# Gated cross-attention and routed experts: last keys weighed per pair of units in 32 by 32 tiles, logits turned, stack rows interleaved, new orders

## The chip, the cores and the metric

One program on one core of a Trainium2 chip. The metric is the device time of an execution in microseconds (us), as the median of a few runs. TensorE (PE; PEld is its weight load), VectorE (DVE), ScalarE (ACT), GpSimd (POOL) and SyncE (SP, which only issues DMAs here) run their own instruction streams and wait for each other through semaphores.

## What is computed

x is 4 x 1024 x 256, the context 4 x 154 x 256, 16 heads of 16 columns, 8 experts, all fp32.

```python
x = x + tanh(g_xattn) * attention(layernorm(x), ctx)      # q, k, v, o: 256 x 256; softmax over 154 keys, scale 1/4
h = layernorm(x)
logits = h @ router_w.T + router_b                        # 8 experts
weights, top1 = max(softmax(logits)), argmax(softmax(logits))
y = (h @ expert_w[top1].T + expert_b[top1]) * weights     # one expert per token
out = x + tanh(g_ffn) * y
```

## The kernel before

Everything is laid out by hand: five tables (PE_STEPS, ACT_STEPS, DVE_STEPS, POOL_STEPS, SP_STEPS) give each named step its place in the engine's order, and the string BANKS gives each TensorE step one of eight PSUM banks. A TensorE step that takes a bank waits for the reader of what stood in it.

Attention runs over 4 batches x 2 halves of 512 queries x 2 groups of 8 heads (`pr`) x 2 sets of four heads (`par`): 32 units, numbered g, of four heads each; units 2u and 2u+1 are a pair.

- rough, maxima: bf16 products of queries and keys (L637), whose maxima over keys (DVE, L976) shift the softmax. max_turn turns them, and max_load puts them as a row of qstack.
- The exact score is one bf16 matmul over 97 rows: query and key are split in bf16 parts, and six products of parts (PARTS) are stacked as 6 x 16 rows of kstack and qstack, with the maximum in row 96. kstack_load (L466) and qstack_load (L474) build the stacks, six DMAs of 16 partitions each, on SP's queue.
- score: per unit four matmuls over the first 128 keys (L660), one per head, and a group of four narrow ones (L664) for the last 26 keys (padded to 32) of each head, head j in PSUM rows 32j to 32j+31.
- exp (ACT, L804) makes probs, five blocks of 512 columns per unit: four heads, and the last keys of all four in the fifth.
- weigh, one step per unit: four fp32 matmuls with 32-column stationary `vals` (L676), one per head, each to its own 32 PSUM rows of one bank, then one 128 x 128 matmul (L678) that adds the last keys of the four heads through `vrem`, a block-diagonal stationary. An fp32 matmul leaves two records in the trace. A column of ones in vals and vrem gives the softmax denominators.
- pv_copy (ACT, L811) empties the bank. den_load, recip, rec_store, rec_load and norm gather the denominators of a pair by DMA, invert them, bring them back through DRAM and scale (attnT). merge puts the two units of a pair together.
- project (L690), residual, stats2 (DVE), pow2 (POOL, L1224: the power -1/2 of a half's variance), apply2, x2_turn (L699, transposes), x2_copy, logits (L710: per 128 tokens the tokens stationary and the router weights, 8 columns, moving), route, route_w, row_store (the normalised rows to DRAM).
- The eight halves are two groups of four. When a group's halves are routed, rank (L722), place, inv_a, inv (L735) and inv_b (DVE, L1135) turn the choices into row numbers, `ids`, of 23 tiles of 128 tokens, sorted by expert. Per tile POOL gathers rows (gather, L1238), TensorE turns them (s_turn, L749) and applies the expert (expert, L762 and L764; both steps handle two tiles), DVE combines (L1144) and POOL scatters (out_scatter, L1247). Gathers and scatters are POOL's indirect DMAs; eight row buffers form a ring, so gather m waits until scatter m-8 has landed.

The numbers of the gather of group 0 are needed from step inv_b 0 on, while TensorE is still in the attention of the last batch.

## Time and profile before

| | us |
|---|---|
| three runs | 454.53, 458.96, 459.4 (median 458.96) |
| the profiled execution | 455.19 |
| its span, first to last instruction | 453.2 |

| engine | busy us | share of the span |
|---|---|---|
| PE | 354.1 | 78% |
| DVE | 267.2 | 59% |
| ACT | 172.4 | 38% |
| POOL | 156.9 | 35% |

Busy times of pipelined matmuls overlap, so the price of a group on TensorE is best read from its start to the start of the next group. Idle time of an engine is put down to what came last of the things it waited for. Of the chain that ended last, DMAs have 35% of the span, TensorE 23%, time in which nothing visible was waited for 14%, DVE 11%.

### The profile page before, as it was taken

Reading aid. Unit: us, or ns where it says so; the run is one execution under the profiler, and the core shown is the slowest. Engines: PE = TensorE matmul, PEld = TensorE weight load, DVE = VectorE, ACT = ScalarE, POOL = GpSimd, SP = SyncE. Lnnn points to the kernel's source line nnn. Section 1 sums busy time; section 2 is a strip of 40 time slices with the busy share of each in tenths; the row PEclk is TensorE's granted clock in tenths of the full one; section 3 lists DMA queues with packets and bytes.
Section 4 is the critical chain, followed back from the end, with each engine's and each line's share of the span. In section 5 each row is a group of like instructions: output and inputs, shape, how many; then the busy total and the mean of one; then the engine's idle time right before and its main releaser. Section 6 shows DMA issues by size and latency. Waiting matters only on the chain.

```text
span 453.2 us, 6462 instructions
## 1 busy us (share of the span) xinstructions
PE 354.1 (78%) x1766; PEld 200.6 (44%) x1766; DVE 267.2 (59%) x739; ACT 172.4 (38%) x372; POOL 156.9 (35%) x177
## 2 busy tenths in 40 slices
PE   2887879979999989899587986989767755675580
PEld 2763324433456344364143543526656544454360
DVE  3759978939958989565465938554463634111120
ACT  2362156735666465555326154663201010111110
POOL 8902024111321021002002000007455757777772
PEclk9699689998998999899969896999997859786876
DMA  5776977892793953986993993436663642324420
GB/s 165 241 245 94 109 110 76 99 162 57 106 125 97 113 144 88 127 133 148 155 111 57 108 158 86 130 111 167 159 163 102 172 134 79 98 86 125 123 79 27
DMA packets 48413, 55.13 MB, mean 122 GB/s; under 512 B 10740, under 2 KB 38134, under 8 KB 48380
## 3 DMA queue, kind: packets, MB, share of 16 engines
q1 hardware_dynamic: 42492, 42.11, 53.5%
q0 software_dynamic: 5888, 12.62, 9.5%
q8 instruction: 16, 0.26, 0.3%
q14 instruction: 17, 0.14, 0.1%
HBM read 28.46 MB, written 14.70 MB: 95 GB/s over the span
## 4 chain that ended last, share of the span: by engine, by line
DMA 35%; PE 23%; issue 14%; DVE 11%; SPq 8%; POOL 5%; ACT 2%; POOLq 0%; DVEq 0%; ACTq 0%
DMA den_pack<-pv 16%; DMA out<-xs,ids 6%; DVE mx L976 5%; DMA rec_row<-rec_rows 4%; PE bank L762 3%; DMA xs<-token_rows,ids 3%; DMA rec_rows<-rec_pack 3%; PE bank L678 3%; PE bank L676 3%; SPq L474 3%; PE bank L637 3%; POOL xs L1238 2%; PE bank L627 2%; POOL out L1247 2%; PE bank L660 2%
## 5 line engine op out<-in xcount | busy, mean ns | idle before, releaser
L976 DVE TENSOR_REDUCE mx<-bank 128x3 f32<-128x462 f32 (+1 forms) x192 | 98.4, 577 | 5.0 <-PE bank L637 4.6
L804 ACT ACTIVATE probs<-bank 128x512 f32<-128x512 f32 x160 | 84.5, 600 | 32.0 <-PE bank L660 29.0
L762 PE MATMUL bank<-ewT,xsT 128*128 x184 | 57.3, 447 | 7.7 <-ACT xsT L904 7.7
L637 PE MATMUL bank<-kblock,qp 128*128 128x462 bf16 (+1 forms) x192 | 52.0, 369 | 12.5 <-DVE mx L976 11.0
L1219 POOL TENSOR_TENSOR qp<-rq,qp 128x512 bf16<-128x512 f32 x16 | 18.4, 1155 | 116.9 <-ACT qp L870 116.9
L1238 POOL DMA_INDIRECT xs<-token_rows,ids x46 | 47.4, 1030 | 28.1 <-DMA out<-xs,ids 15.3
L1144 DVE SCALAR_TENSOR_TENSOR xs<-bank,xs 128x256 f32<-128x256 f32 x46 | 20.0, 477 | 62.7 <-PE bank L764 62.6
L1247 POOL DMA_INDIRECT out<-xs,ids x46 | 46.3, 1008 | 17.6 <-issue 11.2
L904 ACT COPY xsT<-bank 128x512 f32<-128x512 f32 (+1 forms) x24 | 13.6, 569 | 95.1 <-PE bank L749 95.1
L762 PEld LDWEIGHTS bank<-ewT,xsT 128*128 128x128 f32 x184 | 38.0, 229 | 18.3 <-issue 11.9
L660 PE MATMUL bank<-qstack,kstack 97*128 97x512 bf16 x128 | 42.0, 392 | 4.8 <-DVE mx L976 2.9
L749 PE MATMUL bank<-ident,xs 128*128 128x128 f32 x92 | 18.5, 336 | 31.8 <-DMA xs<-token_rows,ids 23.3
L637 PEld LDWEIGHTS bank<-kblock,qp 128*128 128x128 bf16 x192 | 20.0, 104 | 44.3 <-issue 37.2
L678 PE MATMUL bank<-probs,vrem 128*128 128x512 f32 x64 | 36.8, 658 | 0.0
L676 PE MATMUL bank<-probs,vals 128*32 128x512 f32 x256 | 35.7, 631 | 0.6 <-ACT probs L804 0.4
L811 ACT COPY pv<-bank 128x512 f32<-128x512 f32 x32 | 18.8, 587 | 42.5 <-PE bank L678 35.6
L1224 POOL TENSOR_TENSOR rs<-ve,neg_half 128x4 f32<-128x4 f32 x8 | 8.1, 1016 | 73.1 <-DVE ve L930 73.1
L690 PE MATMUL bank<-wT,attnT 128*128 128x256 f32 x128 | 32.7, 402 | 0.6 <-DVE attnT L1030 0.6
L627 PE MATMUL bank<-xnT,wT 128*128 128x512 f32 x64 | 31.8, 627 | 0.0
L749 PEld LDWEIGHTS bank<-ident,xs 128*128 128x128 f32 x92 | 12.8, 172 | 37.9 <-issue 24.4
L690 PEld LDWEIGHTS bank<-wT,attnT 128*128 128x128 f32 x128 | 25.6, 203 | 6.3 <-issue 1.5
L1030 DVE TENSOR_TENSOR attnT<-pv,rec_row 128x512 f32<-128x512 f32 x16 | 10.9, 682 | 27.5 <-DMA rec_row<-rec_rows 17.7
(146 smaller groups left out, 459.1 us busy)
## 6 DMA issues: line engine op xcount, KB each, us to landing
qstack<-qp SPq DMA_DIRECT2D x48, 256.0 KB, 9.8
token_rows<-shared_b SPq DMA_DIRECT2D x8, 1026.0 KB, 8.2
xn<-in_x SPq DMA_DIRECT2D x8, 512.0 KB, 9.2
shared_b<-in_x SPq DMA_DIRECT2D x8, 512.0 KB, 5.1
rec_row<-rec_rows SPq DMA_DIRECT2D x16, 256.0 KB
xs<-in_L_ffn_expert_w SPq DMA_DIRECT2D x2, 1024.0 KB, 8.2
pv<-pv SPq DMA_DIRECT2D x64, 32.0 KB, 2.6
kstack<-kp SPq DMA_DIRECT2D x24, 80.0 KB, 7.3
```

The lines of the kernel that those rows point to most:

```text
L627: mm = pe.matmul(F[:, :], wT[:, 2, kc, c * P:(c + 1) * P], xnT[:, kc, part(hf)], start=kc == 0, stop=kc == C - 1)
L637: pe.matmul(F[:, 0:(hi - lo) * KV], qp[0][:, c, t * P:(t + 1) * P], kblock[:, c, lo:hi, :], start=True, stop=True).then_inc(made["rough"], 1)
L660: mm = pe.matmul(F[:, :], kstack[:, b % 2, slot(h0 + k), 0:P], qstack[:, slot(h0 + k), part(hf)], start=True, stop=True)
L676: pe.matmul(F[32 * j:32 * j + 32, :], vals[:, b % 2, pr, par, j, :], probs[:, g % 2, j, :], start=True, stop=False, skip_group_check=True)
L678: pe.matmul(F[:, :], vrem[:, b % 2, pr, par, :, :], probs[:, g % 2, 4, :], start=False, stop=True, skip_group_check=True).then_inc(made["w ...
L690: mm = pe.matmul(F[:, i * D:(i + 1) * D], attnT[:, pr, t * P:(t + 1) * P], wT[:, 3, pr, :], start=pr == 0, stop=pr == 1)
L749: mm = pe.transpose(F[:, (q * C + c) * P:(q * C + c + 1) * P], xs[:, (TILE0[g] + lo + q) % RING, c * P:(c + 1) * P], ident[:, :])
L762: pe.matmul(F[:, q * D:(q + 1) * D], xsT[:, j % 2, q, kc * P:(kc + 1) * P], ewT[:, bass.ds(e, 1), kc, :], start=kc == 0, stop=False)
L804: act.activation(probs[:, g % 2, k, :], F[:, :], ACT.Exp, scale=SCALE).then_inc(probs_done, 1)
L976: dve.tensor_reduce(mx[:, t, :].rearrange("p (h c) -> p h c", c=C)[:, lo:hi, c], F[:, 0:(hi - lo) * KV].rearrange("p (h k) -> p h k", k=KV ...
L1238: pool.indirect_dma_start(out=xs[:, r, 0:ROW], out_offset=None, in_=rows[g], in_offset=bass.IndirectOffsetOnAxis(ap=ids[:, g % 2, i:i + 1] ...
L1247: pool.indirect_dma_start(out=out_rows, out_offset=bass.IndirectOffsetOnAxis(ap=ids[:, g % 2, i:i + 1], axis=0), in_=xs[:, r, D:2 * D], in ...
```

## The change

Six edits:

1. weigh has only the four vals matmuls. A new TensorE step, weigh_rest, adds the last keys of both units of a pair: eight matmuls with 32 rows and 32 columns each. `vrem` shrinks to the 32 x 32 blocks. So that the eight occupy different places of the array, the last-keys score of head j of an odd unit goes to row group (j + 1) % 4 (`rest_at`).
2. exp of the fifth block and pv_copy wait for weigh_rest instead of weigh; the vals matmuls wait for four blocks instead of five.
3. logits: the router weights, padded with zeros to 32 columns, are stationary, 128 tokens move, and the four token tiles of a half go to four column groups. A copy (lgT_copy, ACT) and one 128 x 128 transpose (lg_turn, PE) turn the result; route reads that.
4. kstack and qstack rows are interleaved: row 6d + i holds part i of column d, so each of the six DMAs writes 16 partitions that are 6 apart, not 16 neighbours.
5. rwT is cleared on POOL at the start and filled after that.
6. All five tables and BANKS are new.

```diff
-        rwT = sb("rwT", [P, C, E])
+        rwT = sb("rwT", [P, C, 32])
-        vrem = sb("vrem", [P, 2, 2, 2, 4, 32])
+        vrem = sb("vrem", [P, 2, 2, 2, 32])
+        lgT = sb("lgT", [P, P])
+        def rest_at(par, j):
+            return (j + par) % 4 * 32
...
-                        sp.dma_start(kstack[i * HD:(i + 1) * HD, n % 2], kp[k][:, :, :]).then_inc(kstack_in, 16)
+                        sp.dma_start(kstack[i:MROW:NP, n % 2], kp[k][:, :, :]).then_inc(kstack_in, 16)
...
-                        sp.dma_start(qstack[i * HD:(i + 1) * HD, :, part(hf)],
+                        sp.dma_start(qstack[i:MROW:NP, :, part(hf)],
...
-                            mm = pe.matmul(F[32 * j:32 * j + 32, :], kstack[:, b % 2, slot(h0 + j), P:KVP],
+                            at = rest_at(par, j)
+                            mm = pe.matmul(F[at:at + 32, :], kstack[:, b % 2, slot(h0 + j), P:KVP],
...
-                    pe.wait_ge(probs_done, 5 * g + 5)
+                    pe.wait_ge(probs_done, 5 * g + 4)
                     F = begin("weigh", g)
...
-                    pe.matmul(F[:, :], vrem[:, b % 2, pr, par, :, :], probs[:, g % 2, 4, :],
-                              start=False, stop=True, skip_group_check=True).then_inc(made["weigh"], 1)
+                    mm.then_inc(made["weigh"], 1)
+                q = pe_at.get(("weigh_rest", step))
+                if q is not None:
+                    b, pr = 2 * q // NU, UNITS[2 * q % NU][1]
+                    pe.wait_ge(probs_done, 5 * (2 * q + 1) + 5)
+                    for j in range(4):
+                        for par in range(2):
+                            at = rest_at(par, j)
+                            mm = pe.matmul(bank[bank_of["weigh", 2 * q + par]][32 * j:32 * j + 32, :],
+                                           vrem[at:at + 32, b % 2, pr, par, :], probs[at:at + 32, par, 4, :],
+                                           start=False, stop=True, skip_group_check=True)
+                    mm.then_inc(made["weigh_rest"], 1)
...
-                    for t in range(TH):
-                        for kc in range(C):
-                            mm = pe.matmul(F[:, t * E:(t + 1) * E], x2T[:, kc, t * P:(t + 1) * P], rwT[:, kc, :],
-                                           start=kc == 0, stop=kc == C - 1)
+                    for kc in range(C):
+                        for t in range(TH):
+                            mm = pe.matmul(F[32 * t:32 * t + 32, 0:P], rwT[:, kc, :], x2T[:, kc, t * P:(t + 1) * P],
+                                           start=kc == 0, stop=kc == C - 1, skip_group_check=True)
                     mm.then_inc(made["logits"], 1)
+                n = pe_at.get(("lg_turn", step))
+                if n is not None:
+                    pe.wait_ge(lgT_done, n + 1)
+                    pe.transpose(begin("lg_turn", n)[:, 0:P], lgT[:, :], ident[:, :]).then_inc(made["lg_turn"], 1)
...
-                    if g >= 2:
+                    if g >= 2 and k < 4:
                         act.wait_ge(made["weigh"], g - 1)
+                    elif g >= 2:
+                        act.wait_ge(made["weigh_rest"], g // 2)
...
-                    F = made_in("weigh", g)
+                    act.wait_ge(made["weigh_rest"], u + 1)
+                    F = bank[bank_of["weigh", g]]
                     act.copy(pv[:, u % 2, par, :], F[:, :]).then_inc(pv_out, 1)
```

The first place is the first units on TensorE (L660/L664 scores, L676 vals, L678 vrem, L637 rough). Before:

```order
L660 MATMUL bank<-qstack,kstack 128x512
L664 MATMUL bank<-qstack,kstack 32x512 x4
L660 MATMUL bank<-qstack,kstack 128x512 x3
L676 MATMUL bank<-probs,vals 32x512 x4
L678 MATMUL bank<-probs,vrem 128x512
L637 MATMUL bank<-kblock,qp 128x462
L637 MATMUL bank<-kblock,qp 128x308
L637 MATMUL bank<-kblock,qp 128x462 x2
L660 MATMUL bank<-qstack,kstack 128x512
L664 MATMUL bank<-qstack,kstack 32x512 x4
L660 MATMUL bank<-qstack,kstack 128x512
```

In the changed kernel the same statements are L669, L674, L686, L696 (vrem) and L646:

```order
L686 MATMUL bank<-probs,vals 32x512 x4
L646 MATMUL bank<-kblock,qp 128x308
L646 MATMUL bank<-kblock,qp 128x462 x2
L646 MATMUL bank<-kblock,qp 128x308
L696 MATMUL bank<-probs,vrem 32x512 x8
L669 MATMUL bank<-qstack,kstack 128x512 x3
L636 MATMUL bank<-xnT,wT 128x512 x2
```

The vrem matmul no longer follows each vals group; eight small ones follow the second vals group of a pair, with rough matmuls between.

The second place is POOL around its last powers: gathers (xs<-token_rows), scatters (out<-xs) and the powers of the last variances (rs<-ve). Before:

```order
L1247 DMA out<-xs,ids 4096x256 x2
L1238 DMA xs<-token_rows,ids 128x513 x2
L1224 TENSOR_TENSOR rs<-ve,neg_half 128x4
L1247 DMA out<-xs,ids 4096x256 x2
L1238 DMA xs<-token_rows,ids 128x513 x2
L1247 DMA out<-xs,ids 4096x256 x3
L1238 DMA xs<-token_rows,ids 128x513 x3
L1247 DMA out<-xs,ids 4096x256 x3
L1238 DMA xs<-token_rows,ids 128x513 x3
```

and now:

```order
L1282 DMA out<-xs,ids 4096x256 x2
L1273 DMA xs<-token_rows,ids 128x513
L1259 TENSOR_TENSOR rs<-ve,neg_half 128x4
L1282 DMA out<-xs,ids 4096x256 x2
L1273 DMA xs<-token_rows,ids 128x513 x3
L1282 DMA out<-xs,ids 4096x256 x2
L1273 DMA xs<-token_rows,ids 128x513 x2
L1282 DMA out<-xs,ids 4096x256 x8
L1273 DMA xs<-token_rows,ids 128x513 x8
```

The last power stands behind 18 gathers and 11 scatters, where it stood behind 14 and 6, and the last eight scatters of group 0 end ahead of the first gather of group 1.

The third place is TensorE around inv 1 (token_of, in_place), the last inverse matmul of group 0. Before:

```order
L660 MATMUL bank<-qstack,kstack 128x512 x3
L676 MATMUL bank<-probs,vals 32x512 x4
L678 MATMUL bank<-probs,vrem 128x512
L664 MATMUL bank<-qstack,kstack 32x512 x4
L660 MATMUL bank<-qstack,kstack 128x512 x2
L735 MATMUL bank<-token_of,in_place 128x46 x8
L660 MATMUL bank<-qstack,kstack 128x512 x2
L676 MATMUL bank<-probs,vals 32x512 x4
L678 MATMUL bank<-probs,vrem 128x512
```

and now:

```order
L674 MATMUL bank<-qstack,kstack 32x512 x4
L669 MATMUL bank<-qstack,kstack 128x512 x2
L696 MATMUL bank<-probs,vrem 32x512 x8
L653 MATMUL bank<-ident,mx 16x128 x4
L669 MATMUL bank<-qstack,kstack 128x512 x2
L674 MATMUL bank<-qstack,kstack 32x512 x4
L759 MATMUL bank<-token_of,in_place 128x46 x8
L710 MATMUL bank<-wT,attnT 128x256 x4
L686 MATMUL bank<-probs,vals 32x512 x4
L669 MATMUL bank<-qstack,kstack 128x512 x3
L710 MATMUL bank<-wT,attnT 128x256 x4
```

It stood among the scores and last units of the final batch; now rough (L646) and max_turn (L653) steps of that batch come shortly ahead of it, and two project steps (L710) after it.

How much of each step stands ahead of three steps on TensorE:

| ahead of | kernel | rough | score | weigh | weigh_rest | project | logits | expert (pairs) |
|---|---|---|---|---|---|---|---|---|
| inv 1, the last inverse matmul of group 0 | before | 192 | 152 | 29 | | 12 | 5 | 0 |
| | now | 192 | 135 | 26 | 13 | 10 | 5 | 0 |
| project 15, the last project step | before | 192 | 160 | 32 | | 15 | 7 | 3 |
| | now | 192 | 160 | 32 | 16 | 15 | 7 | 6 |
| rank 1, the first step of group 1's sorting | before | 192 | 160 | 32 | | 16 | 8 | 7 |
| | now | 192 | 160 | 32 | 16 | 16 | 8 | 10 |

## Rows read from the trace of the kernel before

**Rows 1.** Cores: span and mean granted TensorE clock.

```profile
core 0: 453.2 us, clock 0.893
```

**Rows 2.** Windows: busy time of each engine in stretches of the run.

```profile
core 0: us, PE busy (x) PEld busy (x) DVE busy (x) ACT busy (x) POOL busy (x), PEclk, DMA share, GB/s
0.00:60.00 60.00, 40.49 (x178) 25.43 (x179) 44.68 (x108) 21.17 (x65) 26.79 (x57) 0.88 0.75 168
60.00:310.00 250.00, 222.48 (x1146) 106.40 (x1145) 176.69 (x488) 133.99 (x276) 37.75 (x30) 0.94 0.73 112
...
345.00:453.00 108.00, 65.63 (x312) 49.52 (x310) 29.27 (x86) 11.33 (x21) 74.49 (x74) 0.78 0.35 103
```

**Rows 3.** Timeline, TensorE: start, us, instructions, idle before and its releaser.

```profile
227.75 0.55 PE L637 MATMUL bank<-kblock,qp 128*128 128x462 bf16 x1 [5.41 <-DVE mx L976]
```

**Rows 4.** Timeline of the tail, several engines.

```profile
298.08 0.36 PE L735 MATMUL bank<-token_of,in_place 128*128 128x46 bf16 x8
304.83 0.18 DVE L1135 TENSOR_SCALAR ids<-own_room 128x23 int32<-128x23 f32 x1
305.93 1.52 POOL L1238 DMA_INDIRECT xs<-token_rows,ids  x1 [3.96 <-DVE ids L1135]
336.69 0.17 DVE L930 TENSOR_SCALAR ve<-mv 128x4 f32<-128x4 f32 x1
345.68 1.05 POOL L1224 TENSOR_TENSOR rs<-ve,neg_half 128x4 f32<-128x4 f32 x1
377.80 0.44 DVE L1135 TENSOR_SCALAR ids<-own_room 128x23 int32<-128x23 f32 x1
381.10 1.04 POOL L1238 DMA_INDIRECT xs<-token_rows,ids  x1 [0.30 <-DMA out<-xs,ids]
444.39 0.98 POOL L1247 DMA_INDIRECT out<-xs,ids  x1 [0.30 <-issue]
```

**Rows 5.** Timeline, TensorE, 304.7 to 318.9 us.

```profile
304.74 0.81 PE L660 MATMUL bank<-qstack,kstack 97*128 97x512 bf16 x3
305.48 1.07 PE L676 MATMUL bank<-probs,vals 128*32 128x512 f32 x8
306.47 1.13 PE L678 MATMUL bank<-probs,vrem 128*128 128x512 f32 x2
307.44 1.85 PE L710 MATMUL bank<-rwT,x2T 128*128 128x8 f32 x16
309.21 0.40 PE L664 MATMUL bank<-qstack,kstack 97*32 97x512 bf16 x4
309.54 1.99 PE L690 MATMUL bank<-wT,attnT 128*128 128x256 f32 x8
...
313.43 1.89 PE L690 MATMUL bank<-wT,attnT 128*128 128x256 f32 x8
315.15 1.21 PE L749 MATMUL bank<-ident,xs 128*128 128x128 f32 x8
...
317.90 1.03 PE L762 MATMUL bank<-ewT,xsT 128*128 x4
...
318.88 1.03 PE L762 MATMUL bank<-ewT,xsT 128*128 x4
```

**Rows 6.** Costliest groups of instructions, ScalarE: a 128 x 128 copy.

```profile
L841 ACT COPY vals<-bank 128x128 f32<-128x128 f32 x8 | 1.7, 274 | 3.9 <-PE bank L608 3.9
```

**Rows 7.** Windows, with DMA share and GB/s last: x load, then stack loads.

```profile
27.00:33.00 6.00, 5.46 (x32) 4.07 (x32) 1.79 (x5) 4.50 (x15) 0.00 (x0) 1.00 0.96 309
44.00:56.00 12.00, 9.30 (x35) 4.09 (x36) 12.00 (x25) 1.66 (x3) 0.00 (x0) 0.72 1.15 110
226.00:237.00 11.00, 9.25 (x34) 4.65 (x34) 7.04 (x14) 2.16 (x4) 0.00 (x0) 0.69 1.15 110
```

**Rows 8.** Timeline: the first qstack load, the first maxima row, the first scores.

```profile
40.90 4.16 SPq L474 DMA_DIRECT2D qstack<-qp  x6
54.26 0.58 SPq L482 DMA_DIRECT2D qstack<-nmT  x1
59.21 0.66 PE L660 MATMUL bank<-qstack,kstack 97*128 97x512 bf16 x2 [2.70 <-DVE mx L976]
```

More of the change, by code:

```diff
@@ L38 @@
-    "score": (68, 69, 71, 78, 79, 80, 81, 82, 88, 89, 90, 93, 94, 95, 106, 107, 108, 109, 110, 111, 117, 118, 119,
[7 rows of a table removed]
-    "weigh": (83, 96, 112, 120, 151, 159, 177, 192, 204, 205, 239, 249, 272, 282, 301, 310, 311, 326, 346, 356, 374,
-        384, 411, 413, 432, 442, 450, 451, 463, 470, 478, 482),
-    "project": (185, 209, 265, 292, 305, 317, 366, 388, 423, 428, 455, 459, 481, 483, 494, 495),
-    "x2_turn": (220, 221, 312, 313, 328, 329, 399, 401, 440, 441, 473, 474, 490, 491, 501, 502),
-    "logits": (227, 318, 335, 406, 443, 479, 493, 504),
@@ L51 @@
-    "rank": (436, 507),
-    "inv": (447, 467, 512, 515),
-    "s_turn": (484, 485, 488, 489, 497, 498, 503, 506, 509, 511, 514, 517, 519, 520, 523, 524, 527, 529, 530, 533,
-        535, 536, 539, 540),
-    "expert": (486, 487, 492, 496, 499, 500, 505, 508, 510, 513, 516, 518, 521, 522, 525, 526, 528, 531, 532, 534,
-        537, 538, 541, 542),
+    "ctx_turn": (5, 12, 17, 199),
+    "ew_turn": (6, 7, 8, 10, 14, 19, 20, 21),
+    "keys": (9, 15, 101, 207),
+    "values": (11, 13, 197, 297),
@@ new lines @@
+    "weigh_rest": (96, 126, 158, 193, 218, 240, 273, 293, 326, 356, 395, 419, 458, 476, 495, 512),
+    "project": (208, 212, 265, 272, 277, 283, 334, 346, 408, 413, 464, 469, 508, 511, 523, 524),
+    "x2_turn": (243, 244, 284, 285, 298, 299, 361, 362, 435, 436, 486, 487, 517, 518, 528, 529),
+    "logits": (252, 287, 304, 369, 442, 492, 520, 531),
+    "lg_turn": (257, 291, 307, 378, 447, 494, 522, 533),
+    "rank": (401, 536),
+    "inv": (427, 463, 541, 542),
+    "s_turn": (473, 485, 491, 499, 500, 515, 521, 526, 530, 534, 537, 538, 543, 545, 546, 548, 551, 553, 555, 557,
+        559, 561, 563, 565),
@@ L57 @@
+    "expert": (480, 503, 513, 514, 516, 519, 525, 527, 532, 535, 539, 540, 544, 547, 549, 550, 552, 554, 556, 558,
+        560, 562, 564, 566),
 }
@@ L328, in gated_block @@
                 ("w_turn", "wo_turn", "rw_turn", "ew_turn", "ctx_turn", "keys", "values", "x_turn", "query", "rough",
-                 "max_turn", "score", "weigh", "project", "x2_turn", "logits", "rank", "inv", "s_turn", "expert")}
+                 "max_turn", "score", "weigh", "weigh_rest", "project", "x2_turn", "logits", "lg_turn", "rank", "inv", "s_turn", "expert")}
         weight_in = [sem(f"weight_in{i}") for i in range(4)]
@@ L403, in gated_block @@
                     "x_turn": xnT_done, "query": rq_done, "rough": mx_done, "max_turn": nmT_done, "score": probs_done,
-                    "weigh": pv_out, "project": x1_done, "x2_turn": x2T_done, "logits": lg_done, "rank": pos_done,
+                    "weigh": pv_out, "weigh_rest": pv_out, "project": x1_done, "x2_turn": x2T_done, "logits": lgT_done, "lg_turn": lg_done, "rank": pos_done,
                     "s_turn": xsT_done}
@@ L844, in _ @@
                         for j in range(4):
-                            q = slice(32 * j, 32 * j + 32)
-                            ins = act.copy(vrem[q, b % 2, :, par, j, 16 * par:16 * par + 16],
+                            q = slice(rest_at(par, j), rest_at(par, j) + 32)
+                            ins = act.copy(vrem[q, b % 2, :, par, 16 * par:16 * par + 16],
                                            F[q, D:2 * D].rearrange("p (r s j d) -> p r s j d", r=2, s=2, j=4)[:, :, par, j])
@@ L891, in _ @@
                              F[:, :].rearrange("p (c k) -> p c k", c=C)).then_inc(x2T_done, 1)
+                n = act_at.get(("lgT_copy", step))
+                if n is not None:
+                    if n >= 1:
+                        act.wait_ge(made["lg_turn"], n)
+                    F = made_in("logits", n)
+                    act.copy(lgT[:, :], F[:, 0:P]).then_inc(lgT_done, 1)
                 n = act_at.get(("route_exp", step))
@@ L1165, in _ @@
                     pool.memset(vals[:, :, :, :, :, :], 0.0)
[L1166 removed]
+                    link(pool.memset(vrem[:, :, :, :, :], 0.0))
                     for par in range(2):
```

160 lines of the change are left out of this document (81 added, 79 removed), and 58 rows, old and new, of tables (ACT_STEPS, DVE_STEPS, PE_STEPS).

## The prediction

> **What bounds the kernel now.** I read five views, from coarse to fine. The cores' line gives the span, 453.2 us [rows 1]; the profiled execution's own time is 455.2, so 2.0 us lie around the span, and the median of the three runs, 458.96, is 3.8 above it. I sum against 453.2 and add 5.8 at the end.
>
> The windows split the run in stages [rows 2]. From 60 to 310 us (attention of all four batches) TensorE is busy 222.5 of 250 us, VectorE 176.7, ScalarE 134.0: TensorE is the bound, with 27.5 us of gaps. From 345 on POOL is busy 74.5 of 108 us and TensorE 65.6 at a granted clock of 0.78: there the indirect DMAs set the pace. TensorE's largest gap in the attention is one of 5.41 us at 222, where a maximum of VectorE was late [rows 3].
>
> The timeline of the tail joins the two stages [rows 4]. The last inverse matmul of group 0 stands at 298.1 on TensorE, the row numbers (ids) of group 0 are there at 304.8, and POOL's gathers start. Group 1's chain starts with the last variance (336.7), whose power on POOL runs only at 345.7, behind gathers that wait for landed scatters; group 1's ids come at 377.8. From 381.1 to 444.4 POOL starts 49 indirect DMAs, 1.32 us apart, and the span ends 8.8 us after the last. So the end hangs on two instants: when group 0's ids come, and when group 1's come.
>
> **Prices on TensorE**, start to start, from one undisturbed stretch [rows 5]: three wide scores 0.74 (0.25 each), the narrow score group 0.33, the vals group of a unit 0.99, its vrem matmul 0.97, logits of a half 1.77, one project step 1.72, eight 128-column transposes 1.21 (0.15 each), one expert tile 0.98.
>
> **The last keys in 32 by 32 tiles.** Removed: a vrem matmul per unit, 2 x 0.97 = 1.94 us per pair of units. Added: per pair eight small fp32 matmuls of 512 columns. The trace has no instruction that uses only some row groups. Bounds: all eight side by side cannot beat one full matmul, 0.97; one after another they cost 8 x 0.97 = 7.8. The nearest row is the vals group: four matmuls in four column groups, eight records, 0.99 together instead of 4 x 0.97. Here, too, no two tiles share both row group and column group, and the two that share a column group write different banks. I take 1.0: 0.94 saved per pair, 15.0 over 16 pairs. The wait for the fifth probability moves off the vals group. What it costs elsewhere: pv_copy of the even unit waits for the odd one, but the reciprocal needed both copies already, so at most one copy more stands ahead of it. The even unit's bank is held for one unit longer; that is a rival below.
>
> The Trainium skill speaks against this step: TensorEngine Tiling (Array Packing), section Restrictions and Gotchas, says that different row tiles cannot use the same PSUM bank at the same time. The four tiles of a unit lie in four row groups and write one bank; by that rule a pair costs four rounds, 3.9 us. Without the rule it is 1.0, and no row of before decides.
>
> **Logits with stationary router weights.** 1.77 us go. New: two rounds of four tiles with 128 columns, a quarter of the vals group each, 0.5 in all, plus one transpose, 0.15, and about 0.1 to switch: 0.75. One by one, 16 records at a transpose's 0.15, it would be 2.4 plus 0.15. I take 0.75, nearest to the vals row: 1.02 saved, 8 times. ScalarE gains a copy per half, bounded by its 128x128 copy, 0.27 [rows 6]; ScalarE has room in the attention. On group 1's chain copy, transpose and hand-over are not hidden: +0.8.
>
> **Interleaved stack rows.** Six DMAs of 256 KB per half now fill 16 neighbouring partitions each; while they run, the queues are full at 110 GB/s (44 to 56, 226 to 237), but a stretch in which x is loaded to 128 partitions moves 309 GB/s, also full [rows 7]. A load of 1.54 MB thus holds the queues 14 us; spread over 96 partitions it takes between 5 (at 309) and 14 (no change). I take 7. This agrees with the Trainium skill, SBUF — State Buffer, section Door 1: partitions 0 to 15 reach few ports; by its port formula rows 6 apart reach most. Eight loads shorten by 7 us each, but TensorE waited little for them: the visible cases are the first score, at 59.2, five us after the shifted maxima were sent behind the first load (issued from 40.9) [rows 8], and some of the 27.5. I take 3 us off; bounds 0 and 10.
>
> **New orders.** What stands ahead of group 0's last inverse matmul is counted in the change's table. TensorE does less before it: 13 pairs of last keys, 13 x 0.94 = 12.2; five logits, 5.1; three units weighed fewer, 3 x 1.96 = 5.9; 17 scores fewer, 14 x 0.25 + 3 x 0.33 = 4.5; two projects fewer, 3.4. Sum 31.1. With unchanged gaps, group 0's ids come at 304.8 - 31.1 = 273.7.
>
> Ahead of the last project step: 16 x 0.94 + 7 x 1.02 = 22.2 less, but three more pairs of expert tiles with their transposes, 3 x (1.96 + 0.60) = 7.7 more. Net 14.5: the last variance comes at 322.2. Group 1's ids followed it by 41.1 us, of which 8.9 were the wait for POOL (336.8 to 345.7). POOL's last power now stands behind 29 indirect DMAs, not 20. Those 20 took from 305.9 to 345.7 with one power, 39.8, of which 20 x 1.32 + 1.3 = 27.7 is work and 12 waiting. POOL starts 1.1 us after the ids, now at 274.8. With the same waiting, 29 of them and two powers end at 274.8 + 38.3 + 2.6 + 12 = 327.7, so 0 to 5.5 us of wait remain; I take 3. Group 1's ids: 322.2 + 32.2 + 0.8 + 3 = 358.
>
> From there the end followed by 75.4 us with 51 indirect DMAs; five of these were group 0's and stand ahead of the ids now: 75.4 - 5 x 1.32 = 68.8. POOL has just finished group 0 by then: in all, 92 indirect DMAs took from 305.9 to 444.4, 138.5 us or 18 more than 91 x 1.32, and 274.8 + 46 x 1.32 + 18 is 354. End: 358 + 68.8 = 427, less 3 for the stack loads 424; plus 5.8 makes 430. Predicted: 430 us. Own range: low with no wait for the power and 10 us from the stacks, 420; high with the old wait in full and nothing from the stacks, 439.
>
> **Rivals.**
> 1. *The tiles run in two rounds* (even and odd unit one after the other): 1.94 per pair, nothing saved there. Everything comes 15 us later: 445. For it: the two tiles of a column group may collide. Against: they are in different rows and banks.
> 2. *Slower: the row groups take turns* at the one bank (the rule above), or all eight go singly. 3.9 per pair adds 2.9 x 16 = 46: 476; singly 7.8: over 530. It decides from a price per pair of 1.0 + 29 / 16 = 2.8 us. For it: nothing in the trace shows row groups side by side. Against: column groups do share one bank side by side in the vals group.
> 3. *No change: TensorE's work falls but its gaps grow.* VectorE has 176.7 us of its own in the 250, and a bank held one unit longer makes later matmuls wait for pv_out. A wait of 1.4 us per pair (22.2 / 16) eats all that was saved by price; then the last variance comes at 344, group 1's ids at 380 and the end of the span at 449: 455, and up to 459 if the wait for the power stays too. For it: gaps like the 5.41 already come from VectorE's in-order queue. Against: the order was laid out anew, with other work between the units, and VectorE is at 71%.
> 4. *The interleaving does nothing*: 433, inside the range.
>
> **How the numbers follow.** Forecast (with rival 4) 0.70, rival 1 0.12, rival 3 0.10, rival 2 0.08. The range must drop at most 0.2: from 415, since in the lucky case more gaps close than I count and the clock of the tail rises, to 450, which takes in rival 1 and the better half of rival 3. Measurements of this kernel tell about 1% (4.6 us) from nothing. Faster: forecast, rival 1 and a third of rival 3, 0.85. Same: 0.07. Slower: 0.08.
>
> **What would show it.** The eight vrem matmuls of a pair should take about 1.0 us from their start to the next group's; 1.9 is rival 1, 3.9 or more rival 2. The logits group plus its transpose should take under 1 us. The stretch of a stack load should show 200 GB/s or more and half the length. Group 0's ids should come near 271 to 274, group 1's near 355 to 358, with at most 5 us between the last variance and its power. TensorE's gaps from 60 to the end of the attention should stay near 27 us; if they reach 45, rival 3 was right. The forecast fails most easily where gaps were assumed unchanged under a wholly new order.

## The result: 1.5% faster, a quarter of what was forecast, and the profile after

| | before | changed |
|---|---|---|
| time, median of 5 runs | 458.96 us (454.53 to 460.66) | 450.97 us (448.82 to 453.49) |
| ratio of the times | | 0.985 (95%: 0.981 to 0.989) |
| profiled execution: time, span | 455.2, 453.2 us | 453.5, 451.8 us |
| on TensorE: last keys of a pair, logits of a half | 2 x 0.97, 1.77 us | 1.02, 0.76 us |
| ids of group 0 | 304.8 us | 275.5 us (forecast 273.7) |
| last variance | 336.7 us | 341.5 us (forecast 322.2) |
| ids of group 1 | 377.8 us | 374.6 us (forecast 358) |
| end of the span behind them | 75.4 us | 77.2 us (forecast 68.8) |

The forecast was 430 us with a range to 450; the time is just above it. Here and below a median takes in all runs of a kernel, a ratio and its interval leave out the slow ones, more than 1.5% above the fastest of the same kernel.

The windows of the changed kernel, to hold against [rows 2]:

```profile
core 0: us, PE busy (x) PEld busy (x) DVE busy (x) ACT busy (x) POOL busy (x), PEclk, DMA share, GB/s
0.00:60.00 60.00, 41.75 (x174) 27.31 (x175) 40.50 (x105) 21.62 (x65) 26.87 (x59) 0.97 0.63 170
60.00:310.00 250.00, 210.55 (x1361) 90.43 (x1363) 185.95 (x501) 133.81 (x281) 44.98 (x38) 0.92 0.52 121
```

From 60 to 310 us TensorE is busy 12 us less than before, and its gaps (time without a matmul) are 250 - 210.6 = 39.5 us where they were 27.5: what the new forms took off TensorE came back as idle time. The DMA engines are busy 52% of this stretch and not 73%.

More than half of the 12 us more is one wait, the longest of TensorE in this stretch, at the very first scores (TensorE's timeline, then SyncE's):

```profile
68.03 1.44 PE L669 MATMUL bank<-qstack,kstack 97*128 97x512 bf16 x3 [7.09 <-DMA qstack<-nmT]
```
```profile
57.99 4.28 SPq L483 DMA_DIRECT2D qstack<-qp  x6
62.32 0.78 SPq L491 DMA_DIRECT2D qstack<-nmT  x1
```

In the new order of SyncE the maxima row (qstack<-nmT) is issued behind the second half's query load; before, it went ahead of that load (54.3 and 60.3 us) and the first scores stood at 59.2 us [rows 8]. Now they stand at 68.0.

The parts themselves cost what was forecast. Timeline of TensorE (start, us, instructions):

```profile
267.00 1.09 PE L696 MATMUL bank<-probs,vrem 32*32 32x512 f32 x16
268.02 0.60 PE L653 MATMUL bank<-ident,mx 128*16 128x128 f32 x4
...
300.18 0.64 PE L730 MATMUL bank<-x2T,rwT 128*32 128x128 f32 x16
300.68 1.06 PE L686 MATMUL bank<-probs,vals 128*32 128x512 f32 x8
302.31 0.33 PE L736 MATMUL bank<-ident,lgT 128*128 128x128 f32 x1 [0.56 <-ACT lgT L925]
302.57 1.09 PE L696 MATMUL bank<-probs,vrem 32*32 32x512 f32 x16
```

The eight tiles of a pair (16 records) take 1.02 us from start to start, 267.00 to 268.02; logits 0.50 and their transpose 0.26. And the tail, the counterpart of [rows 4] (VectorE's last variance and both ids, POOL's last power):

```profile
275.47 0.18 DVE L1169 TENSOR_SCALAR ids<-own_room 128x23 int32<-128x23 f32 x1
...
341.47 0.17 DVE L964 TENSOR_SCALAR ve<-mv 128x4 f32<-128x4 f32 x1
...
343.84 1.05 POOL L1259 TENSOR_TENSOR rs<-ve,neg_half 128x4 f32<-128x4 f32 x1
...
374.62 0.18 DVE L1169 TENSOR_SCALAR ids<-own_room 128x23 int32<-128x23 f32 x1
```

Group 0's ids are 29 us sooner, the last variance 5 us later than before. Between those two instants the gain is lost. TensorE just behind the first (start, us, instructions, idle before and its releaser):

```profile
269.32 0.37 PE L759 MATMUL bank<-token_of,in_place 128*128 128x46 bf16 x8
273.55 3.78 PE L710 MATMUL bank<-wT,attnT 128*128 128x256 f32 x8 [3.86 <-DVE attnT L1064]
277.26 1.78 PE L686 MATMUL bank<-probs,vals 128*32 128x512 f32 x8
...
287.41 1.09 PE L773 MATMUL bank<-ident,xs 128*128 128x128 f32 x4 [5.01 <-issue]
288.43 1.93 PE L686 MATMUL bank<-probs,vals 128*32 128x512 f32 x8
```

Two waits, 3.9 us for normalised attention (attnT) and 5.0 us ahead of the transposes of gathered rows (xs), and behind each a vals group that takes 1.8 to 1.9 us, not 1.0. The windows show the lower granted clock (the number ahead of the last two); the last one is the tail:

```profile
270.00:280.00 10.00, 6.45 (x21) 3.46 (x22) 4.07 (x18) 1.99 (x6) 2.81 (x3) 0.66 0.34 100
280.00:293.00 13.00, 7.99 (x45) 2.65 (x43) 5.29 (x19) 3.95 (x9) 6.48 (x7) 0.74 0.75 191
...
345.00:450.00 105.00, 64.10 (x268) 44.90 (x268) 26.28 (x80) 10.50 (x20) 64.90 (x63) 0.69 0.30 89
```

### The profile page after: what moved, and what is told of

Same layout as the page of the kernel before. It is cut to its first block, busy times and chain, and to the rows that moved or that the text cites. A ratio compares the mean times of both kernels' runs of the same rounds, so it can differ in the third digit from the quotient of the medians.

```text
span 451.8 us, 6881 instructions
## 1 busy us (share of the span) xinstructions
PE 345.0 (76%) x1966; PEld 183.0 (41%) x1966; DVE 269.9 (60%) x739; ACT 173.5 (38%) x380; POOL 156.7 (35%) x178
## 4 chain that ended last, share of the span: by engine, by line
DMA 33%; PE 21%; SPq 16%; issue 12%; DVE 10%; POOL 4%; ACT 3%; POOLq 0%; DVEq 0%; ACTq 0%
SPq L483 8%; DMA out<-xs,ids 7%; PE bank L786 7%; DMA xs<-token_rows,ids 6%; DMA den_pack<-pv 5%; DMA rec_row<-rec_rows 3%; DMA rec_rows<-rec_pack 3%; DMA qstack<-qp 3%; SPq L475 2%; SPq L507 2%; DMA xs<-in_L_ffn_expert_w 2%; PE bank L710 2%; PE bank L686 2%; PE bank L669 2%; POOL xs L1273 2%
## 5 line engine op out<-in xcount | busy, mean ns | idle before, releaser
L831 ACT ACTIVATE probs<-bank 128x512 f32<-128x512 f32 x160 | 86.4, 603 | 52.5 <-PE bank L669 34.7
L786 PE MATMUL bank<-ewT,xsT 128*128 x184 | 61.8, 474 | 12.9 <-ACT xsT L938 12.6
L1273 POOL DMA_INDIRECT xs<-token_rows,ids x46 | 47.3, 1029 | 49.3 <-DVE ids L1169 21.1
L646 PE MATMUL bank<-kblock,qp 128*128 128x462 bf16 (+1 forms) x192 | 53.4, 354 | 7.2 <-DVE mx L1010 6.1
L669 PE MATMUL bank<-qstack,kstack 97*128 97x512 bf16 x128 | 44.2, 409 | 16.4 <-DMA qstack<-nmT 7.1
L786 PEld LDWEIGHTS bank<-ewT,xsT 128*128 128x128 f32 x184 | 39.4, 237 | 27.2 <-issue 20.8
L1254 POOL TENSOR_TENSOR qp<-rq,qp 128x512 bf16<-128x512 f32 x16 | 18.4, 1157 | 68.8 <-ACT qp L898 68.8
L710 PE MATMUL bank<-wT,attnT 128*128 128x256 f32 x128 | 36.0, 433 | 6.1 <-DVE attnT L1064 3.9
L686 PE MATMUL bank<-probs,vals 128*32 128x512 f32 x256 | 37.0, 655 | 1.2 <-DVE rq L1046 1.2
L646 PEld LDWEIGHTS bank<-kblock,qp 128*128 128x128 bf16 x192 | 17.4, 100 | 48.3 <-issue 42.4
L710 PEld LDWEIGHTS bank<-wT,attnT 128*128 128x128 f32 x128 | 27.4, 220 | 13.6 <-issue 4.7
L669 PEld LDWEIGHTS bank<-qstack,kstack 97*128 97x128 bf16 x128 | 10.8, 99 | 46.7 <-issue 26.6
L839 ACT COPY pv<-bank 128x512 f32<-128x512 f32 x32 | 17.2, 588 | 23.6 <-PE bank L696 23.6
```

The costliest lines, as they stand in the source:

```text
L646: pe.matmul(F[:, 0:(hi - lo) * KV], qp[0][:, c, t * P:(t + 1) * P], kblock[:, c, lo:hi, :], start=True, stop=True).then_inc(made["rough"], 1)
L669: mm = pe.matmul(F[:, :], kstack[:, b % 2, slot(h0 + k), 0:P], qstack[:, slot(h0 + k), part(hf)], start=True, stop=True)
L686: mm = pe.matmul(F[32 * j:32 * j + 32, :], vals[:, b % 2, pr, par, j, :], probs[:, g % 2, j, :], start=True, stop=False, skip_group_check= ...
L710: mm = pe.matmul(F[:, i * D:(i + 1) * D], attnT[:, pr, t * P:(t + 1) * P], wT[:, 3, pr, :], start=pr == 0, stop=pr == 1)
L786: pe.matmul(F[:, q * D:(q + 1) * D], xsT[:, j % 2, q, kc * P:(kc + 1) * P], ewT[:, bass.ds(e, 1), kc, :], start=kc == 0, stop=False)
L831: act.activation(probs[:, g % 2, k, :], F[:, :], ACT.Exp, scale=SCALE).then_inc(probs_done, 1)
```

## The experiments

Runs are compared by their ratio to the kernel before, measured beside them, since its median moved between 459.0 and 463.0 us. A pair is two units that differ in `par` alone. The kernels of the second half stand on the orders of the kernel before.

### Under the new orders

**e1, the new orders with the old forms.** The three code parts are undone in the changed kernel (old forms of L696 and L730 at the same places, blocks of rows). The coupling stays: both units' last keys are still weighed in one step behind the second unit, and both sums are copied out behind it. One of the three:

```diff
-                    for j in range(4):
-                        for par in range(2):
-                            at = rest_at(par, j)
-                            mm = pe.matmul(bank[bank_of["weigh", 2 * q + par]][32 * j:32 * j + 32, :],
-                                           vrem[at:at + 32, b % 2, pr, par, :], probs[at:at + 32, par, 4, :],
+                    for par in range(2):
+                        mm = pe.matmul(bank[bank_of["weigh", 2 * q + par]][:, :], vrem[:, b % 2, pr, par, :, :],
+                                       probs[:, par, 4, :],
```

> The changed kernel's orders on all five engines, with the three code parts undone: last keys weighed in one 128-row tile per unit again (two per pair, at the step of the pair's rest), the old logits of eight 128-column passes at the step of the transpose, stack rows in blocks. Theory A (TensorE's time in attention counts nearly in full, and the new orders themselves give back what the code parts bring): the code parts take 15 us (rest) and about 7 us (logits) of TensorE's time and the short stack loads some more, so this kernel is 15 to 25 us slower than the changed one: 466 to 476 us, ratio to before 1.015 to 1.04. Rival B (gaps absorb TensorE's savings, the gain of 8 us comes from the orders): 449 to 455 us, ratio 0.98 to 0.99. In between (455 to 462) both have a share.

Measured: 514.8 us, ratio 1.119 (1.111 to 1.128), far beyond theory A. The new orders together with the coupling cost 12%; tiles, logits and interleaving bring it all back, and a little. What the orders alone would cost is not shown: no run has them without the coupling, which e10 below finds dear by itself.

**e3, rows in blocks**, of qstack as shown and of kstack in the same way.

```diff
-                        sp.dma_start(qstack[i:MROW:NP, :, part(hf)],
+                        sp.dma_start(qstack[i * HD:(i + 1) * HD, :, part(hf)],
```

> The changed kernel with its stack rows in blocks again (16 rows of one part together, as before), nothing else altered. Theory A (interleaved rows only shorten the six transfers of a load, of which little lies on the path): the median qstack transfer lands in about 10 us and not 5.2, and the time rises by 1 to 5 us: 452 to 456. Rival B (the new orders issue the loads later and lean on their being short): over 458 us, with new TensorE waits on qstack. Rival C (all of it hidden): 450 to 452 us.

Measured: 502.0 us, ratio 1.094 (1.084 to 1.104). Rival B: 51 us for this one edit. A load's stretch in the changed kernel and in e3 (windows, DMA share and GB/s last), and what waits for it in e3:

```profile
260.00:266.00 6.00, 5.56 (x43) 1.88 (x42) 6.00 (x13) 1.66 (x4) 0.00 (x0) 1.00 1.08 217
228.00:234.00 6.00, 5.56 (x34) 1.75 (x30) 6.00 (x13) 2.83 (x5) 0.00 (x0) 1.00 1.11 222
```
```profile
263.00:274.00 11.00, 9.73 (x74) 3.81 (x74) 5.82 (x17) 5.24 (x11) 0.00 (x0) 1.00 1.18 111
```
```profile
ACT qp L898 <- DMA qstack<-qp: 48.5, 4, 16.6
DVE attnT L1064 <- DMA rec_row<-rec_rows: 29.5, 7, 8.9
DVE rec_pack L1054 <- DMA den_pack<-pv: 25.7, 6, 10.1
PE bank L669 <- DMA qstack<-nmT: 16.2, 1, 16.2
```

The queues are full in both, at 111 or at 217 to 222 GB/s, so 1.54 MB take 14 or 7 us: seven microseconds, eight times, is 56. The 51 us measured are nearly all of it. Most of the waits that grew are ScalarE's and VectorE's; TensorE's one wait for the maxima row at the first scores is 16.2 us here and 7.1 in the changed kernel. Between e1 and e3 lie only the tiles and the logits: 1.119 - 1.094 is 12 us, of the 15 + 8 = 23 us of TensorE's work that they save.

**e2, turns of three in POOL's tail.** POOL's table from the second group's first scatter on: scatter, scatter, scatter, gather, gather, gather.

> The changed kernel with POOL's order of the tail alone altered: from the second group's first scatter on, three scatters and three gathers in turn, as in the kernel before, in place of two and two. Theory A (the turns of two let POOL's queue wait for a scatter's landing, 1.49 us per transfer against 1.32): the end comes 69 us behind the second ids and not 77, so 442 to 445 us, and the waits of the gathers on written slots (17 us) mostly vanish. Rival B (the tail is bound by the landing of gathers or by TensorE at its lower clock, and the order of POOL only moves the wait): 449 to 453 us, waits moved to the y of the combine.

Measured: median 451.5 us, in rival B's range, but from 446.7 to 456.5, and no ratio is settled. The mechanism is as in theory A: transfers in turns of three start 1.3 us apart, while the changed kernel's turns of two have a wait in each (POOL's timeline, changed kernel, then e2):

```profile
405.48 1.03 POOL L1282 DMA_INDIRECT out<-xs,ids  x1 [0.30 <-issue]
...
409.14 1.05 POOL L1273 DMA_INDIRECT xs<-token_rows,ids  x1 [1.32 <-DMA out<-xs,ids]
410.50 1.02 POOL L1273 DMA_INDIRECT xs<-token_rows,ids  x1 [0.31 <-issue]
```
```profile
408.36 0.98 POOL L1282 DMA_INDIRECT out<-xs,ids  x1 [0.30 <-issue]
409.65 1.05 POOL L1273 DMA_INDIRECT xs<-token_rows,ids  x1 [0.30 <-DMA out<-xs,ids]
```

The span ends 72.3 us behind the second ids (375.5 to 447.8), 4.9 less than 77.2 and 3.5 more than the forecast's 68.8; where the 3.5 come from was not looked into. In the two profiled executions it is a gain of 4 us; the medians do not show it.

**e4, TensorE unblocked.** The first transposes of gathered rows moved behind score 144, project 10 behind score 137.

> The changed kernel with two of TensorE's steps moved later: the first pair's transposes of gathered rows (they stood ahead of weigh 27, score 141 and rest 13) go behind score 144, with ScalarE's copy of them; projection 10 (ahead of weigh 26 and scores 135 to 137) goes behind score 137. Theory A (TensorE's own order blocks it 5.0 us for the first gathers and 3.9 us for the normed attention, and that is what makes the last variance late): both waits fall below 1.5 us, the last variance comes 5 to 9 us sooner (333 to 337 us into the span), the end 4 to 8 us sooner: 443 to 447 us. Rival B (the chain den, merge, rec and norm bounds this stretch, TensorE's gap only moves to the next projection): last variance within 2 us of 341.5, time 449 to 453 us.

Measured: 451.5 us, ratio 0.980 (0.972 to 0.987), which does not part from the change's 0.985. Rival B, by another mechanism than it named:

```profile
281.98 0.40 PE L674 MATMUL bank<-qstack,kstack 97*32 97x512 bf16 x4
289.67 1.09 PE L773 MATMUL bank<-ident,xs 128*128 128x128 f32 x4 [7.29 <-DMA xs<-token_rows,ids]
```

TensorE did the other work first and then waited 7.3 us for the same landing, at 289.7 instead of 287.4. The 3.9 us wait was gone, and still the last variance came at 343.1.

**e7 and e8, the store of rows out of the gathers' way.** SyncE's store of rows 4 (1 MB) moved behind the denominators of units 26 and 27; e8 with e4's edit as well.

> The changed kernel with SyncE's order alone altered in one place: the 1 MB store of rows 4 goes behind the loads of the denominators of units 26 and 27 and not ahead of the twelfth load of reciprocals, and the residual load that waits for its landing goes behind the reciprocals' load 13. Theory A (that store, beside the first eight gathers, makes the first gathers land 11 us after their start and the reciprocals 11.5 us after theirs, and the blocked residual load holds the denominators behind it): the first transposes of gathered rows start at 282 to 284 and not 287.4 us, the norm of pair 12 at 281 to 284 and not 290.2 us, the last variance 3 to 6 us sooner: 445 to 448 us. Rival B (eight gathers slow themselves, the store matters not): first transposes still at 286 to 288 us, time 449 to 453 us.

> e4's and e7's edits together. In e4 TensorE reached the first transposes at 282.3 us and waited there for 7.3 us, so its gain was lost to the gathers' late landing. Theory A: with both the waits of e4 (7.3 us) and of the changed kernel (5.0 and 3.9 us) are nearly gone, last variance at 330 to 335 us and not 341.5, the end 6 to 10 us sooner: 441 to 445 us. Rival B (a chain of denominators, merge and reciprocals of 16 us a pair bounds this stretch whatever TensorE does): last variance 338 to 342 us, time 448 to 452 us.

Measured: e7 454.6 us, ratio 0.989 (0.984 to 0.995); e8 450.7 us, 0.972 (0.961 to 0.982). e7 met neither forecast: its first transposes come at 285.4 us, two sooner than the change's, but a wait of 3.3 us for attnT is still there and the last variance is at 344.2, three later. e8's first transposes stand at 279.8 us with a wait of 1.1, so that step worked, and still its last variance is at 339.4, two microseconds sooner than the change's. Of the 8.9 us of waits, 7.8 are gone. The median did not fall; the ratio is 6 us better, but rests on two runs (443.6 and 450.1 us), and the intervals overlap. Median and last variance are what e8's rival B forecast, by which a chain outside TensorE sets the pace in this stretch. That it is the chain named there, these two runs do not show.

### Under the old orders

**e5, the interleaving alone**, in the kernel before.

> The kernel before with one edit: the stack rows interleaved as in the changed kernel. A load of one half's queries then takes about 7.7 us and not 13.7 (as the two forms did in e3 and the changed kernel), 6 us less, eight times. Theory A (the old orders were laid around long loads, so most of a load is hidden; what shows of them is 10.2 us of ScalarE's waits on the load and part of the 21.1 us of waits on den_pack, which queue behind it): 2 to 12 us less, 447 to 457 us. Rival B (each load counts in full, as it did under the new orders, where blocks cost 51 us): 410 to 420 us. Rival C (hidden in full): 457 to 461 us.

Measured: **433.3 us, ratio 0.940 (0.932 to 0.948)**. None of the three forecasts held; the edit is worth 6%, 26 us. This one edit beats the whole change by 18 us in the medians. Its windows, and its waits beside those of before (us in total, times, longest; before first):

```profile
60.00:310.00 250.00, 234.10 (x1235) 114.78 (x1234) 185.90 (x520) 137.49 (x281) 47.99 (x40) 0.95 0.54 125
```
```profile
DVE rec_pack L1020 <- DMA den_pack<-pv: 21.1, 9, 5.6
DVE attnT L1030 <- DMA rec_row<-rec_rows: 17.7, 7, 6.6
ACT qp L870 <- DMA qstack<-qp: 10.2, 5, 3.1
ACT qp L863 <- DMA qstack<-qp: 3.0, 2, 2.1
```
```profile
DVE rec_pack L1020 <- DMA den_pack<-pv: 11.1, 4, 4.1
DVE attnT L1030 <- DMA rec_row<-rec_rows: 6.3, 4, 2.3
ACT qp L863 <- DMA qstack<-qp: 1.3, 1, 1.3
```

TensorE's gaps fall from 27.5 to 15.9 us. VectorE's waits on the denominators (den_pack, 8 KB each) and on the reciprocals' way back (rec_row, 256 KB each) fall by 21.4 us, ScalarE's on the load itself by 11.9. These transfers were late behind loads of 14 us.

**e6, all three code parts on the old orders** (banks of TensorE handed out anew). **e9**, its control: e5 with new banks only.

> All three code parts of the change on the orders of the kernel before: rests of a pair right behind the pair's second weigh, the logits' transpose three steps behind the logits, ScalarE's copies of a pair's two sums together, banks of TensorE handed out anew by age. Theory A (code parts add up: what e5 gains, and 13 us that rest and logits brought between e1 and e3): 13 us below e5, so 434 to 444 us, better than the changed kernel, whose new orders would then cost time. Rival B (the old orders make TensorE wait where the rest now needs both units' exponentials and a bank is held longer, so the new orders were needed for the new code): 450 to 470 us, with bank waits on ScalarE's pv copies and DVE's maxima.

> A control for the two runs beside it: e5's kernel (before with interleaved rows, 433.3 us) with nothing altered but TensorE's banks, handed out anew by the same rule as in e6, e10 and e11 (the bank whose last reader is oldest). Theory: within 1% of e5, 430 to 438 us; then what e6 lost belongs to its code parts. Rival: the new banks make TensorE wait for readers, over 445 us, and e6's loss is partly theirs.

Measured: e6 462.4 us, ratio 0.997 (0.991 to 1.004), in rival B's range; e9 432.6 us, 0.942 (0.934 to 0.950), as its theory had it. The banks cost nothing; tiles and logits, which take 23 us off TensorE, cost 25 us (0.997 - 0.942). The bank waits that rival B of e6 named are small, though: TensorE waits 2.1 us in all for copies of sums from 60 to 310 us.

**e10, the coupling alone**: e9 with both units' last keys weighed behind the second unit, in the old form; the last exponential and both copies wait for that step, as in the change. **e11**: the same with tiles.

```diff
+                q = pe_at.get(("weigh_rest", step))
+                if q is not None:
+                    pe.wait_ge(probs_done, 5 * (2 * q + 1) + 5)
+                    for par in range(2):
+                        mm = pe.matmul(bank[bank_of["weigh", 2 * q + par]][:, :], vrem[:, b % 2, pr, par, :, :], ...
```

> e9's kernel with one thing more: the last keys of two units are weighed behind the pair's second weigh, but in the old form (one 128-row matmul per unit), so TensorE's work is that of e9 and only the coupling of two units is new: both sums are copied out together, the first unit's bank and its last exponentials are held until then, the copies of both sums stand together on ScalarE. Theory A (the coupling is what the change pays: TensorE waits more than the tiles save): 10 to 35 us above e9, 445 to 468 us, gaps of TensorE from 60 to 310 us at 30 us and more where e5 had 15.9. Rival B (the coupling costs nothing, e6 lost by its logits' detour over ScalarE): within 4 us of e9.

> e10's kernel with the rests in the change's 32 by 32 tiles, old logits: what the tiles save by themselves once the pair is coupled. Theory A (TensorE counts in attention): 16 times 0.94 us less than e10, so 10 to 15 us below it. Rival B (with the coupling's gaps TensorE is no longer what bounds): within 4 us of e10. Against e6 (462.4 us, the same with the new logits) it also tells what the new logits bring: theory, e6 is 3 to 7 us faster; rival, their detour over ScalarE's queue and back costs as much as it saves.

Measured: e10 476.1 us, ratio 1.036 (1.030 to 1.042); e11 464.2 us, 1.009 (1.005 to 1.014). With TensorE's work unchanged the coupling costs 43.6 us, 2.7 us a pair, more than any theory gave. The tiles then bring 12 us of their 15, and the logits (e11 to e6) 2 us by the medians and 6 by the ratios, of their 8. Windows of e9 and of e10, and in e10 the wait of ScalarE's exponentials on the pair's last keys (L691), which e9 does not have:

```profile
60.00:310.00 250.00, 234.42 (x1241) 117.66 (x1240) 187.49 (x528) 137.61 (x282) 50.01 (x41) 0.96 0.54 127
```
```profile
60.00:310.00 250.00, 213.69 (x1088) 99.28 (x1086) 176.50 (x481) 126.28 (x262) 32.97 (x27) 0.92 0.47 108
```
```profile
ACT probs L821 <- PE bank L691: 13.2, 4, 5.3
```

The gaps of TensorE rise from 15.6 to 36.3 us.

**e12 and e13, the halves of the coupling; e15, both.** e12: the first sum is copied out only with the second. e13: the last exponential of a unit waits until both units before are weighed. Each unit is still weighed by itself.

```diff
-                    if g >= 2:
-                        act.wait_ge(made["weigh"], g - 1)
+                    if g >= 2:
+                        act.wait_ge(made["weigh"], g - 1 if k < 4 else g // 2 * 2)
```

> e9's kernel (432.6 us; old weighing of each unit by itself) with one half of the coupling alone: ScalarE copies the first unit's sum out only with the second's (as all coupled kernels do), so that its denominators set out some 5 us later, the merge has to wait for their landing, and its bank is held longer. Theory A (the time from the pair's last copy to its norm, 20.0 us in e9, 23.4 in e10, is the path: most of the coupling's 43.6 us is here): 450 to 470 us. Rival B (the hold of the exponentials, e13, is what costs): within 8 us of e9, up to 441 us.

> e9's kernel with the other half alone: the last exponential of a unit (its last keys' row of the buffer) waits until both units of the pair before are weighed, as where the rests are weighed together; copies and banks as in e9. Theory A (the copies' chain costs, e12): within 8 us of e9, 430 to 441 us. Rival B (ScalarE's queue stands 4 to 5 us at each such wait, seen four times with 13.2 us in e10, and every exponential behind it is late): 445 to 465 us.

> e9's kernel with e12's late copy and e13's hold together, still with each unit weighed by itself. All waits of the coupled kernel e10 are then there, with TensorE's matmuls where they were in e9. Theory A (the two halves cost more together than the 18 and 5 us that they cost alone, since each leaves the other's slack in place): 465 to 478 us, near e10's 476.1. Rival B (they add up, and the 20 us left come from the first unit's last keys being weighed later on TensorE itself): 452 to 460 us.

Measured: e12 450.8 us, ratio 0.981 (0.975 to 0.987); e13 437.3 us, 0.950 (0.944 to 0.955); e15 457.6 us, 0.991 (0.986 to 0.996). Against e9's 0.942 these are 18, 4 and 23 us, so the halves add up: the time that rival B of e15 forecast. Theory A held for e12, if barely, and for e13. The late copy is the larger part. VectorE's waits for denominators in e9 and in e12, from 60 to 310 us:

```profile
DVE rec_pack L1020 <- DMA den_pack<-pv: 7.7, 4, 2.4
```
```profile
DVE rec_pack L1020 <- DMA den_pack<-pv: 21.3, 5, 6.9
```

The chain of a pair grows in step. From the start of its second copy on ScalarE to the start of its norm on VectorE pass 20.0 us in e9, 21.3 in e12, 21.8 in e15 and 23.4 in e10 (means of 16 pairs). If every pair stood in line, 16 times these differences would be 21, 29 and 54 us; measured are 18, 23 and 44. This is an estimate, and fits a chain that bounds the attention, but no run cut the chain itself.

The remaining 20 us between e15 and e10 are not settled. What still differs is that the first unit's last keys are multiplied a unit later on TensorE, just ahead of the copies; that this is the cause was not tried by itself.

**e14, the logits without the coupling**: e9 with the change's logits; their copy lies in the first context tile.

```diff
-        lgT = sb("lgT", [P, P])
+        lgT = ctxA[:, 0:P]
```

> e9's kernel with the change's logits alone (router weights stationary, a copy and a transpose; the copy lies in the first context tile, idle by then, and the stationary columns beyond the eighth are a neighbour's or zero, since there is no room otherwise). No coupling. Theory A (attention is bound by TensorE here, gaps of 15.6 us in 250): 8 logits at about 1.0 us less, 3 to 8 us below e9: 425 to 430 us, the fastest so far. Rival B (as between e11 and e6, 1.9 us): 430 to 433 us, the detour over ScalarE eats it.

Measured: **430.6 us, ratio 0.938 (0.934 to 0.942)**, the fastest kernel of the study, 20 us below the change. Against e9 it is 2 us, within both intervals, and in rival B's range, not theory A's.

The last variance sums it up (VectorE's timeline; e5, e10, e15, e14, against 341.47 in the changed kernel):

```profile
316.79 0.17 DVE L930 TENSOR_SCALAR ve<-mv 128x4 f32<-128x4 f32 x1
```
```profile
355.12 0.17 DVE L948 TENSOR_SCALAR ve<-mv 128x4 f32<-128x4 f32 x1
```
```profile
336.73 0.38 DVE L930 TENSOR_SCALAR ve<-mv 128x4 f32<-128x4 f32 x1
```
```profile
310.37 0.17 DVE L945 TENSOR_SCALAR ve<-mv 128x4 f32<-128x4 f32 x1
```

## Why the prediction was wrong

The sum was built on TensorE as the bound, with gaps that stay. The prices of TensorE's own work held; the two terms on what waits for what missed, in opposite directions, and by luck of that the total is off by only 21 us. With 26 us in place of 3 for the loads and 43.6 in place of nothing for the coupling, both as measured under the old orders, the sum would be 451; it leaves the new orders out, so that it meets the measured 451.0 is in part chance.

1. **Prices of tiles and logits** (1.0 us a pair, 0.75 us): held, at 1.02 and 0.76. Rivals 1 and 2 are out. The rule of the Trainium skill (TensorEngine Tiling (Array Packing), Restrictions and Gotchas), that different row tiles cannot use one PSUM bank at a time, is not what this trace shows: four row groups, each with its own column group, write one bank and the eight tiles of two banks take the time of one matmul. By the rule they would have taken 3.9 us (an estimate: four rounds of 0.97).
2. **Length of a load** ("I take 7" us, 5 to 14): held. The full queues move 217 to 222 GB/s in place of 110 [rows 7]. The Trainium skill (SBUF — State Buffer, Door 1) says that DMA bandwidth depends on how many of the 16 SBUF ports the partitions reach. The trace agrees in direction: 16 neighbouring rows are slow, rows six apart twice as fast.
3. **"I take 3 us off; bounds 0 and 10"** for the loads: the first failed step. It was read from TensorE's waits alone. The edit alone is worth 26 us (e5), and 51 under the new orders (e3 against the change). Before, the loads were hidden from TensorE, but not from the denominators and reciprocals that share the queues. The rows for it were there in the trace of before, as waits of VectorE (21.1 and 17.7 us) and ScalarE (13.2 us); the prediction counts none of them, though these engines feed TensorE. The first scores, a case that it named, went the other way under SyncE's new order: from 59.2 to 68.0.
4. **"At most one copy more stands ahead of it"** for the last keys: the second failed step, and the larger. It was put at nothing in the sum. Coupling two units costs 43.6 us on the old orders (e10), of which the late copy is 18 and the held exponentials 4; for the other 20 the cause stays open. The reciprocal does need both copies, as was said; but the first unit's denominators used to be on their way by then, and merge and reciprocal wait for them. Now their load starts with the second's: VectorE's waits for denominators grow from 7.7 to 21.3 us (e12).
5. **"With unchanged gaps"**, rival 3: its outcome, work that falls while gaps grow, was the true one and had a chance of 0.10. Its price of 1.4 us per pair to eat the whole gain was passed (2.7 by e10). The bank held until the copy (pv_out), which it named as the cause, was not the way: TensorE waits for these copies 0.6 us in all in the changed kernel and 2.1 in e10. TensorE's gaps rose from 27.5 to 39.5 us, between the 27 of the forecast and the 45 that was to prove the rival; 7.1 of the 12 are the wait of the first scores, which no rival had. The change came out ahead of before only because the loads paid for it: with rows in blocks it stands at 1.094 (e3).
6. **Group 0's ids at 273.7**: 275.5, but as a balance of the same two errors (the interleaving alone moves them by -20.0 us, 304.8 to 284.8 in e5; the coupling by +28.0, 280.8 in e9 to 308.8 in e10), so it confirms little. **Last variance at 322.2**: 341.5. **Wait for the last power, taken as 3 us**: 2.4 (341.47 to 343.84). **36 us from the last variance to group 1's ids**: 33.2.
7. **68.8 us from the second ids to the end**: 77.2. The term took 1.32 us per transfer from an order with turns of three. Turns of two put a wait of about 1 us in each; e2 gives 72.3 with turns of three, so 3.5 us stay open.

The new orders: with all three code parts they are better than the old ones by 5.5 us in the ratios (0.997 in e6, 0.985). From a pair's second copy to its norm pass 17.4 us in the changed kernel and 22.9 in e6, so they seem to hide part of what the coupling costs. Whether they are good or bad for a kernel without the coupling, no run shows.

## What to carry to other kernels

An edit that saves time on the busiest engine and ties two independent chains together has to be priced by the chain, not by the engine: ask what used to be under way while the second half was still missing. A transfer that the busiest engine never waits for can still delay all that shares its queues; read the waits of the engines that feed the bound, and count them when the transfer gets shorter. And where a change bundles a layout edit with a new algorithm and new orders, run the layout edit by itself first: here it was the best part, and the rest took back two thirds of it (26 us against 8).

## What the runs showed of the hardware

- Eight fp32 matmuls of 32 rows by 32 columns and 512 moving columns, four row groups in each of two PSUM banks, take 1.02 us together, close to one matmul on all 128 rows (0.97 [rows 5]).
- Loads between SBUF tiles move 110 to 111 GB/s where each transfer fills 16 neighbouring partitions and 217 to 222 GB/s where its 16 partitions are six apart; the queues are full in both (DMA share 1.08 to 1.18).
- Behind each of the waits of 3.9 and 5.0 us of the changed kernel's TensorE, the vals group takes 1.8 to 1.9 us where it takes 1.0 elsewhere; the granted clock there is 0.66 and 0.74 on the mean of the stretches, a mix of the level of 2.4 GHz and that of 1.2. In the tail (345 us on) TensorE was granted 0.69 of full speed on the mean against 0.78 before [rows 2], with about as much busy time (64.1 of 105 us, 65.6 of 108). Why it was lower is not shown.
